# Clearing the next stage's semaphores on SyncE, the first stage's on four engines, the first layer norm of cross-attention ahead of its weight splits, and the first context load moved up

## What was changed

`start_counts` takes an engine and a share of the list, and clears and raises each semaphore in one pass. The first stage's are shared out over VectorE, GpSimd, ScalarE and TensorE. The later stages' are cleared by SyncE, one trip before the last, ahead of the next stage's early loads; `next_cleared` is gone. In L0 the first context load is issued in the third trip ahead, before the key mask, instead of in the second. In cross-attention VectorE normalises first and splits the low part of the key weights, then of the query weights, afterwards; GpSimd zeroes `pT` one step later, under a semaphore of its own (`zeroed`); the wait on `setup` moves from the heads of the programs into `queries`.

```diff
-    def start_counts(self, nc):
-        for s, _ in self.sems:
-            nc.gpsimd.sem_clear(s)
-        for s, per in self.sems:
+    def start_counts(self, engine, share=slice(None)):
+        for s, per in self.sems[share]:
+            engine.sem_clear(s)
             if per:
-                nc.gpsimd.sem_inc(s, per)
+                engine.sem_inc(s, per)
@@ stage_l0, sync @@
-            def load_mask(i):
+            def load_first(i):
                 if first_trip(i):
+                    sp.dma_start(ctxT[:], cv[0]).then_inc(ctx_loaded, 16)
                     for b2 in range(2):
...
             def load_ctx(i):
+                if first_trip(i):
+                    return
                 sp.wait_ge(v_ps, 2 * i)
...
+            def clear_following(i):
+                if isinstance(i, int) and i == TRIPS - 1:
+                    following.start_counts(nc.sync)
+
             def load_following(i):
                 if last_trip(i):
-                    sp.wait_ge(next_cleared, 1)
                     sp.wait_ge(stored, 16 * 2)
                     following.load(sp)
...
-            pr.staggered(sp, [(3, load_x), (3, load_mask), (2, load_ctx), (2, load_res),
-                              (1, load_following), (0, store)])
+            pr.staggered(sp, [(3, load_x), (3, load_first), (2, load_ctx), (2, load_res),
+                              (0, clear_following), (1, load_following), (0, store)])
@@ stage_l0, gpsimd (stage_l1 and stage_cross likewise) @@
-            def clear_following(i):
-                if first_trip(i):
-                    following.start_counts(nc)
-                    nc.gpsimd.sem_inc(next_cleared, 1)
...
-                (1, normalise(0)), (1, normalise(1)),
-                (1, clear_following)])
+                (1, normalise(0)), (1, normalise(1))])
@@ stage_l1, gpsimd @@
-                (3, clear_following), (2, front_edge), (1, read_out(0)), (1, read_out(1)),
+                (2, front_edge), (1, read_out(0)), (1, read_out(1)),
@@ stage_cross, sync @@
+            def clear_following(n):
+                if n == LAST - 2:
+                    following.start_counts(nc.sync)
@@ stage_cross, gpsimd @@
-            nc.gpsimd.memset(pT[0][:], 0.0).then_inc(setup, 1)
-            nc.gpsimd.memset(pT[1][:], 0.0).then_inc(setup, 1)
+            def zero(hs):
+                if hs == 0:
+                    nc.gpsimd.memset(pT[0][:], 0.0).then_inc(zeroed, 1)
+                    nc.gpsimd.memset(pT[1][:], 0.0).then_inc(zeroed, 1)
...
-            staggered_halves(pool, [(2, rstd), (1, normalise(0)), (1, normalise(1)),
-                                    (2, ctx_for_v), (1, residual), (3, ctx_for_k),
-                                    (None, clear_following)])
+            staggered_halves(pool, [(2, rstd), before_half(2)(zero), (1, normalise(0)), (1, normalise(1)),
+                                    (2, ctx_for_v), (1, residual), (3, ctx_for_k)])
@@ stage_cross, scalar @@
-            act_e.wait_ge(setup, 4)
...
                 for h in range(H):
                     act_e.wait_ge(q_ps, NU * i + h // 2 + 1)
+                    act_e.wait_ge(setup, 2)
                     nc.scalar.activation(qT[:, h, :], ...)
...
             def turned(i, hs):
+                act_e.wait_ge(zeroed, 2)
                 act_e.wait_ge(pT_ps, 2 * i + 2)
@@ stage_cross, vector @@
-            dve.wait_ge(setup, 4)
...
             def lo_k_q(hs):
-                weight_lo(K, hs)
-                weight_lo(Q, hs)
+                if hs:
+                    weight_lo(K, hs)
+                    weight_lo(Q, hs)
+            def first_lo_k(hs):
+                if hs == 0:
+                    weight_lo(K, hs)
+            def first_lo_q(hs):
+                if hs == 0:
+                    weight_lo(Q, hs)
...
             def turned(i, hs):
+                dve.wait_ge(zeroed, 2)
                 dve.wait_ge(pT_ps, 2 * i + 1)
...
             staggered_halves(dve, [(2, norm_in), (1, softmax_in(0)), (1, softmax_in(1)),
-                                   (1, softmax_sum(0)), (2, norm_out), (1, values(0)),
+                                   (1, softmax_sum(0)), (2, norm_out),
+                                   before_half(2)(first_lo_k), (1, values(0)),
                                    (1, softmax_sum(1)), (1, values(1)),
-                                   (0, output), (1, turned), (2, weighted),
+                                   (0, output), (1, turned), before_half(2)(first_lo_q),
+                                   (2, weighted),
@@ stage_cross, tensor @@
-            pe.wait_ge(setup, 4)
@@ build, the opening block @@
             @block.vector
             def _(dve):
                 nc.vector.memset(pr.neg_half[:], -0.5)
+                first.start_counts(nc.vector, slice(0, None, 4))
 
             @block.gpsimd
             def _(pool):
-                first.start_counts(nc)
+                first.start_counts(nc.gpsimd, slice(1, None, 4))
+
+            @block.scalar
+            def _(act_e):
+                first.start_counts(nc.scalar, slice(2, None, 4))
+
+            @block.tensor
+            def _(pe):
+                first.start_counts(nc.tensor, slice(3, None, 4))
```

More of the change, by code:

```diff
@@ L254, in stage_l0 @@
         hb_ready, out_ready = sem("hb_ready", 1), sem("out_ready", 1)
-        next_cleared = sem("next_cleared", 0)
         following = yield Stage(sems)
@@ L1479, in stage_cross @@
         bv_in, v_row_ready = sem("bv_in", 0), sem("v_row_ready", 0)
-        setup, rep_ready, c_ps, c_ready = (sem(n, 0) for n in (
-            "setup", "rep_ready", "c_ps", "c_ready"))
+        setup, zeroed, rep_ready, c_ps, c_ready = (sem(n, 0) for n in (
+            "setup", "zeroed", "rep_ready", "c_ps", "c_ready"))
         x_loaded, ctx_loaded, res_loaded = (sem(n, 16) for n in
@@ L1638, in store @@
                 sp.dma_start(ov[hs][i - 1 - TRIPS * hs], outt[:]).then_inc(stored, 16)
+            def clear_following(n):
+                if n == LAST - 2:
+                    following.start_counts(nc.sync)
             def load_following(n):
                 if n == LAST - 1:
-                    sp.wait_ge(next_cleared, 1)
                     sp.wait_ge(stored, 16 * (LAST - TRIPS + 2))
                     following.load(sp)
-            staggered_halves(sp, [(None, load_following), before_half(3)(load_k_q), before_half(2)(load_v_o),
+            staggered_halves(sp, [(None, clear_following), (None, load_following),
+                                  before_half(3)(load_k_q), before_half(2)(load_v_o),
                                   (3, load_ctx), (3, load_x), before_half(3)(load_bias),
```

## The computation

```python
def reference(x, ctx, key_mask, add_mask, ...):        # x, ctx: (64, 64, 256)
    # L0: cross-attention, 16 heads of 16, boolean key mask; MLP 256-1024-256, tanh GELU
    h = layer_norm(x, ln1_w, ln1_b)
    q, k, v = h @ q_w + q_b, ctx @ k_w + k_b, ctx @ v_w + v_b
    s = where(key_mask, q k^T / 4, finfo.min)
    x = x + (softmax(s) v) @ cproj_w + cproj_b
    x = x + gelu(layer_norm(x, ln2_w, ln2_b) @ fc_w + fc_b) @ proj_w + proj_b
    # L1: RWKV block, 32 heads of 8: token shift, mixing, a scan over the 64 tokens, gate, FFN
    xa = layer_norm(x); sx = shifted(xa) - xa
    r, k, v, g, w = projections of xa + sx * (maa + tanh(...))
    s_t = k_t v_t^T + w_t * s_(t-1); out_t = r_t (u * k_t v_t^T + s_(t-1))
    x = x + (group_norm(out) * g) @ Wo.T
    x = x + sigmoid(xr2 @ Wfr.T) * (relu(xk2 @ Wfk.T)**2 @ Wfv.T)
    # L2: two cross-attentions, 16 heads of 128, with one more key and value (bias_k, bias_v)
    for n in (1, 2):
        h = layer_norm(x, ln_n)
        q, k, v = h @ wq + bq, ctx @ wk + bk, ctx @ wv + bv      # 256 -> 2048
        x = x + softmax(q [k; bias_k]^T / sqrt(128)) [v; bias_v] @ wo + bo
    x = x + gelu(layer_norm(x) @ w_fc1 + b_fc1) @ w_fc2 + b_fc2
    # L3: grouped-query attention, 32 heads of 8 on 8 key heads, additive mask; norm at the end
    return layer_norm(x + attention(x, ctx, add_mask) @ Wo + bo) * gamma + beta
```

## The kernel as it stood

| | before |
|---|---|
| median of three runs | 3830.62 us (3827.39 to 3832.39) |
| the profiled execution's own time | 3829.59 us |
| its span | 3827.7 us |
| mean granted TensorE clock | 0.968 |
| TensorE busy | 3514.8 us (92%) |
| VectorE busy | 2399.9 us (63%) |
| ScalarE busy | 1458.7 us (38%) |
| GpSimd busy | 1292.4 us (34%) |

### Its profile

One profiled execution on the slowest core, in us unless ns is written; L12 is line 12 of the kernel. 1 busy time (PEld: TensorE's weight loads), 2 busy tenths in 40 slices (PEclk: granted clock), 3 DMA queues, 4 the chain that ended last, 5 costly groups with the idle time before them and its releaser, 6 DMA issues. The chain is left out here.

```text
span 3827.7 us, 79506 instructions
## 1 busy us (share of the span) xinstructions
PE 3514.8 (92%) x30112; PEld 3073.2 (80%) x30112; DVE 2399.9 (63%) x4217; ACT 1458.7 (38%) x2693; POOL 1292.4 (34%) x1155
## 2 busy tenths in 40 slices
PE   5888868999995999999999999999999997999996
PEld 4777756666663899999999999999899996777775
DVE  4666637777873555555555555555655554888886
ACT  2333323344442433344443443344443332444443
POOL 1222216777773222222222222222222221333433
PEclk8999988999997999999999999999999999999998
DMA  2111110000002011121111211112111112111110
GB/s 82 33 33 33 36 52 17 16 25 22 19 19 74 31 33 33 38 85 43 33 33 33 81 41 33 44 33 66 56 33 33 33 40 64 33 37 43 32 43 18
DMA packets 174262, 151.76 MB, mean 40 GB/s; under 512 B 51712, under 2 KB 169312, under 8 KB 174048
## 3 DMA queue, kind: packets, MB, share of 16 engines
q1 hardware_dynamic: 169376, 144.49, 12.7%
q10 hardware_dynamic: 4800, 6.10, 0.5%
HBM read 121.19 MB, written 29.36 MB: 39 GB/s over the span
## 5 line engine op out<-in xcount | busy, mean ns | idle before, releaser
L1896 DVE TENSOR_TENSOR x_oT_lo<-psum,x_oT_hi 128x512 fp32r<-128x512 f32 x256 | 177.1, 692 | 254.1 <-ACT x_oT_hi L1765 254.1
L1759 ACT COPY x_pT<-psum 64x256 f32<-64x256 f32 x256 | 94.2, 368 | 621.8 <-PE psum L2002 617.2
L1687 POOL TENSOR_TENSOR x_pn<-x_sc,x_rs 128x512 f32<-128x512 f32 x128 | 134.5, 1051 | 575.4 <-DVE x_rs L1870 575.4
L1744 ACT ACTIVATE x_qT<-psum,x_bq_scaled 128x256 f32<-128x256 f32 x512 | 215.0, 472 | 159.8 <-PE psum L1924 159.8
L160 PE MATMUL psum<-l_wproj,l_act 128*128 128x256 f32 x1024 | 229.6, 382 | 29.7 <-ACT l_act L409 14.9
L1736 ACT ACTIVATE x_kT<-psum,cols 128x256 f32<-128x256 f32 x512 | 215.0, 471 | 104.7 <-PE psum L1924 103.1
L160 PEld LDWEIGHTS psum<-l_wproj,l_act 128*128 128x128 f32 x1024 | 191.9, 190 | 67.4 <-ACT l_act L409 21.3
L2016 PE MATMUL psum<-x_pT,x_v 128*128 128x128 f32 x2048 | 239.0, 275 | 1.7 <-DVE x_pT L1889 1.7
L2016 PEld LDWEIGHTS psum<-x_pT,x_v 128*128 128x128 f32 x2048 | 234.2, 192 | 2.1 <-issue 1.9
L1855 DVE TENSOR_REDUCE x_mx<-psum 128x8 f32<-128x520 f32 x128 | 88.8, 694 | 231.8 <-PE psum L1981 231.8
L906 POOL TENSOR_TENSOR l_m<-l_rT,l_st 128x512 f32<-128x512 f32 x128 | 189.8, 1502 | 91.4 <-DVE l_st L1168 72.1
(11 more groups left out here) (268 smaller groups left out, 9098.5 us busy)
## 6 DMA issues: line engine op xcount, KB each, us to landing
x_ctxT<-in_ctxT SPq DMA_DIRECT2D x64, 256.0 KB, 2.7
scratch<-l_outt SPq DMA_DIRECT2D x32, 256.0 KB, 2.2
l_x_in<-scratch SPq DMA_DIRECT2D x32, 256.0 KB, 2.7
l_x_res<-scratch SPq DMA_DIRECT2D x32, 256.0 KB, 3.2
x_x_in<-scratch SPq DMA_DIRECT2D x32, 256.0 KB, 3.0
cross_part<-x_outt SPq DMA_DIRECT2D x32, 256.0 KB, 2.6
x_x_res<-cross_part SPq DMA_DIRECT2D x32, 256.0 KB, 3.4
x_x_in<-cross_mid SPq DMA_DIRECT2D x32, 256.0 KB, 3.2
```

The costliest lines, as they stand in the source:

```text
L1687: nc.gpsimd.tensor_tensor(pn[t][:], sc[t][:, :, 0:S], rs[:, t, :].unsqueeze(2).to_broadcast([P, H, S]), ALU.mult).then_inc(p_ready, 1)
L1744: nc.scalar.activation(qT[:, h, :], bank(PS, 4 + h // 2, [2, T])[:, h % 2, :], ACT.Identity, bias=bq_scaled[:, hs, h:h + 1], scale=SCALE). ...
L1759: nc.scalar.copy(dst, src).then_inc(pT_ready[1], 1)
L1896: nc.vector.tensor_tensor(oT[1][part], bank(PS, (5, 6, 7, 0)[n], [4, P]), oT[0][part].bitcast(F32), ALU.subtract).then_inc(o_lo, 1)
```

## Forecast, written ahead of the run

TensorE was taken as the limit in steady trips, so only fills save time: 6.5 + 3.7 + 5.6 + 8.2 = 24 us, less 2 us for new waits, giving 3809 us, range 3800 to 3820 us.

## Measured

Run time went down by 0.58%.

The kernel takes 3809.57 us, median of six runs (3806.88 to 3813.95), against 3831.51 us for the kernel before, also six runs (3827.39 to 3837.59): a ratio of 0.9942, 95% interval 0.9929 to 0.9955. It is 0.58% faster. The prediction was 3809 us.

A forecast was written before the change was run, and what follows sets the result against it.

The forecast's parts named there:

- L1's start: Start of stage L1: GpSimd's 7.20 us before its first norm step, less 1.5 us waiting for VectorE, saves 5.6 us.
- The opening: Kernel start: clearing shared by four engines (3 us) and no TensorE wait for the context, 6.5 us for both.
- The context load: First key projection: its 4.07 us wait for the context goes with that load ahead of the mask, whose landing may hold part.
- L0's first trips: Residual sum after the output projection: freed from GpSimd's clearing, it begins at 55.4 instead of 59.13 us, saving 3.7 us.
- Cross-attention's start: Norm moved ahead of the low parts: key products begin at about 1226.8 instead of 1235.0 us, saving 8.2 us.
- Clearing on SyncE free: Later stages' clearing on SyncE falls between a store and the next output and should cost nothing.
- The new waits on ScalarE: Waits on setup, eight in each of 64 trips; those before a trip's last two heads may delay scores: 2 us lost.
- The strongest rival: All 512 new waits on setup are exposed at about 0.06 us each, 31 us, giving about 3838 us.

## Afterwards

### Why the prediction was right, and where its steps were not

The kernel went from 3831.51 to 3809.57 us, 0.58% (0.45 to 0.71%), where 3809 us was predicted. The main cause is as predicted: at four places where TensorE is empty because a stage or its first trips are being filled, something unneeded stood on the path, and what was taken away there was gained once and mostly kept. TensorE's busy time did not move (3514.8 and 3513.9 us). By the two traces the gains are 6.0 us up to L0's first key tiles, 6.7 us more up to L0's first output (12.75 us by then), 5.4 us at L1's start and 8.1 us at the start of cross-attention. Two of them were isolated in place: with the new order of cross-attention alone its first key product came 8.1 us sooner after the stage's opening (3821.7 us, 0.9986, 0.9976 to 0.9995), and with the later stages' clearing on SyncE, and only the single pass beside it, L1's first norm step gained 5.6 us on top of what L0 had gained (3821.06 us, 0.9974, 0.9961 to 0.9987).

**The opening, predicted 6.5 us, measured 6.0 us: right in size, half wrong in its steps.** Predicted were 3 us from four engines clearing and some 4 us from the context load, less something for the mask. Measured were 1.2 us at the first norm, the 4.1 us that TensorE had stood for the context, and 0.7 us because the eight products of the first key projection took 3.05 instead of 3.75 us. The first meeting of the engines, after which the loads go out, did come sooner: the first load went out at 2.97 us instead of 8.38 us. But the norm gained only 1.2 us (12.15 to 10.91 us). The constant rows released VectorE at 9.40 us; a step of 1.00 us followed, and then 0.52 us of waiting for the activation. With the clearing merely in one pass on GpSimd the loads went out at 6.16 us and the norm began at 9.96 us, sooner than with four engines. The rows released GpSimd at 9.18 to 9.42 us in the three kernels whose weight loads on ScalarE began by 3.2 us, and at 8.39 to 8.90 us in three where they began at 6.1 to 8.4 us. The Trainium skill (Trainium Kernel Development and Optimization, Key Constraints) says that loads issued from several engines' queues run on the same DMA engines and interleave. By that rule, the traces agree, but whether ScalarE's loads or SyncE's own next ones delay the rows was not separated.

What four engines brought beyond the single pass, they brought at the key projection. With four engines alone it began at 22.34 us, in the two kernels with the single pass on GpSimd at 22.72 and 23.00 us, and before at 25.18 us. TensorE had then stood 2.44 us instead of 4.18 and 3.90 us, and the eight products took 1.97 us instead of 3.66 and 3.75 us.

**The context load: right, with its bound.** Alone it removed TensorE's wait of 4.07 us, but the mask landed at 25.04 us instead of 23.70 us and the key tiles gained only 2.8 us; the kernel took 3824.12 us (0.9993, 0.9983 to 1.0002). The prediction had set something aside for the mask. In the whole change VectorE's mask step ended at 22.84 us, only 0.2 us before the key tiles: the mask is the next bound there.

**L0's first trips, predicted 3.7 us, measured 6.7 us: the term was mis-sized.** The residual sum was said to begin 0.8 us after TensorE, which no run shows; it begins within 0.1 us (projection 45.82 + 1.97 us, sum at 47.82 us), which makes the wait behind GpSimd's clearing 4.5 us. The other 2.2 us go with the clock. From the transposes of the probabilities to the output projection it took 6.75 us before and 6.00 us after, and from the residual sum to the first output 27.96 and 26.52 us. The transposes ran in a stretch with a granted clock of 0.50 before and 0.87 after. At 60.06 us, after 3.76 us of idle, eight key products took 3.78 us; after the change, at 49.35 us and without that idle time, they took 1.89 us. So the shorter fill here also left TensorE more often at the upper of its two levels. The Trainium skill (TensorE: Matmul & The Clock Gate, What's actually happening) puts it so: "the default state is throttled, and activity releases the throttle"; the rows agree, with 0.50 in the stretches after idle and 1.00 in the busy ones.

**A step that was missed altogether: the single pass.** The change also clears and raises each semaphore in one go. That alone, on GpSimd, made 204 instructions fewer, took L0's clearing from 10.21 to 6.59 us, and gained 0.14% (3825.26 us, 0.9986, 0.9977 to 0.9996). It is also in the 0.26% of the clearing on SyncE and in the 0.25% of the four engines, so that these two are worth some 0.12% and 0.11% beyond it, with 0.1% of uncertainty on each number. What it is worth inside the whole change was not run.

**L1's start, predicted 5.6 us (7.20 less 1.5 us is 5.7 us), measured 5.4 us: right.**

**Cross-attention's start, predicted 8.2 us, measured 8.1 us: right, with two small errors that cancel.** The norm began 0.2 us after the stage's first load, not 1.1 us, and took 5.4 us to the transposes, not 4.3 us. In the kernels that leave this stage's order alone, the key products came 14.9 to 15.9 us after that load, depending on when the query weights landed; so the new order is worth 7.1 to 8.1 us.

**Clearing on SyncE free: right as far as the traces show.** In L0's last trips SyncE still waited 28.9 us for one output. The only loss that looked like SyncE's, 5.3 us between L1's start and its end, is not. Of it 3.8 us fall into L1's last trip, where the last two groups of eight products ran at half clock in this profile (3.75 and 3.78 us, before 1.96 and 1.99 us). But so they did in three of the five profiled kernels in which SyncE clears nothing, and they ran at full clock when the same change was run with three engines in the opening instead of four (L1's last output then 17.9 us ahead instead of 14.7 us). The other 1.6 us went between L1's first transposes and its first output, where SyncE clears nothing, again with products at half clock in other places than before. Why the clock is back in time in some profiles and not in others was not isolated.

**The new waits on ScalarE, predicted to cost 2 us: nothing that shows.** ScalarE's idle time ahead of the query copies was 159.8 us before and 161.4 us after for 256 waits on TensorE, and with those waits and the new order alone the steady trips of cross-attention took the 29.91 us of before in all four quarters. The strongest rival, that 512 such waits are all exposed and the kernel ends at 3838 us, is excluded.

**How the total came out.** Predicted: 24 us less 2 us for the waits. Measured in the profile: 12.75 + 5.4 + 8.1 = 26.2 us at the fills and 1.9 us in L0's later trips, less 5.3 us of clock in L1 and 0.6 us over the rest of the program, 22.2 us. The predicted total is thus nearer than its terms, and that is luck: an undersized term, a cost that did not come and a gain in L0's later trips were offset by an unforeseen loss of clock.

**Open.** A trip of L0 took 30.70 us after the change instead of 30.80 us, and trips of cross-attention's second and third quarter 30.02 us instead of 29.91 us, at unchanged work. The first came in all three kernels in which several engines clear in the opening and in none of the others, also when TensorE was not one of them. The second came only in the two kernels with the whole change, not with the new order alone and not with the clearing on SyncE alone. The cause was not found; they are worth 1.3 us gained and about 3 us lost.

### What to carry to other kernels

In a kernel that TensorE bounds, look for gains where it is empty: the first trips of each stage. What an engine does there that no trip needs (clearing, zeroing, splitting weights that come second) can be moved to an engine that only waits, and its time is gained once. Count the clock level of the matmuls behind the gap with it: here it made 2.2 of the 6.7 us in L0's first trips. When an early meeting is brought forward, ask which load that was already in flight will then share the DMA engines with the new ones.

### What the runs showed of the hardware

- Clearing each semaphore and raising it at once took fewer instructions than a pass of clears and a pass of raises: 204 fewer for all stages, and 6.59 instead of 10.21 us on GpSimd for L1's list of 85.
- The granted clock at the same place of nearly the same program differed between profiles: each of L1's last two groups of eight products took 1.96 to 1.99 us in three of them and 3.70 to 3.78 us in five, worth 3 to 4 us of the whole.
- The eight products of the first query projection take 3.58 to 3.75 us in every trace, although the granted clock is shown as 1.00 from 15 to 20 us; later ones of the same shape take 1.89 us. The granted clock shown around TensorE's first work is not to be relied on here; the durations are.
- The pace of L0's loop shifted by 0.1 us in 30 us with a change outside it, in the opening.
